# A two-tower recommendation kernel: layer 1 ahead of the crossed part of layer 2, and masks between two gates

### What is the reference?

```python
def dice(x, alpha):
    p = jax.nn.sigmoid(x)
    return p * x + (1.0 - p) * alpha * x

def din_attention(target, seq, length, p):            # seq: 2048 x 200 x 16, float32
    t = jnp.broadcast_to(target[:, None, :], seq.shape)
    inp = jnp.concatenate([t, seq, t - seq, t * seq], axis=-1)
    h = dice(inp @ p['aW1'] + p['ab1'], p['aal1'])     # 64 -> 16
    h = dice(h @ p['aW2'] + p['ab2'], p['aal2'])       # 16 -> 8
    score = (h @ p['aW3'] + p['ab3'])[..., 0]
    mask = jnp.arange(L, dtype=jnp.int32)[None, :] < length[:, None]
    score = jnp.where(mask, score, 0.0)
    return jnp.einsum('bl,bld->bd', score, seq)

pool1 = din_attention(target1_emb, seq1_emb, seq1_len, p)
pool2 = din_attention(target2_emb, seq2_emb, seq2_len, p)
emb = jnp.concatenate([user_emb, pool1, target1_emb, pool2, target2_emb], axis=1)
return mlp(emb, p)                                     # 80 -> 32 -> 16 -> 1
```

### What was edited?

Five things are moved, and no arithmetic is added or left out.

- TensorE: the first half of layer 1 now stands ahead of the crossed part.
- ScalarE: the two Silus of x2 no longer stand together. The second goes behind the Silu of layer 1's second half. The four weight spreads of a tile are split into two and two.
- VectorE: the mask of tile t+3 is made between the two gates of tile t, and not after the reductions. The head's parameters are prepared ahead of the loop, and not in slots 24 to 30.
- GpSimd: the product with the mask is two instructions of 400 columns, each waiting for its own gate, and not one of 800.
- SyncE: one late load of parameters (w32) is moved to the start, so that the head's parameters can be prepared there.

```diff
 # ScalarE
                         nc.scalar.activation(G1[:, s % TURN, a].rearrange("p (n m) -> p n m", n=2), x1[:, :, 0:W2C],
                                              ACT.Silu).then_inc(silu1_done, 1)
+                    if a == 0 and 1 <= s < NT - 1:
+                        spread_weights(s + 1, (2, 3))
+                    if s >= 1:
+
+                        t, b = s - 1, a
+                        if a == 0:
+                            act.wait_ge(x2_done, t + 1)
+                        if t >= 2:
+                            act.wait_ge(h2_done, 2 * t - 3 + b)
+                        nc.scalar.activation(G2[:, t % 2, b * W2C:b * W2C + W2C], x2[:, b, 0:W2C],
+                                             ACT.Silu).then_inc(silu2_done, 1)
                     if a == 1 and s + 2 < NT:
-                        spread_weights(s + 2)
-                    if a == 0 and s >= 1:
-                        t = s - 1
-                        act.wait_ge(x2_done, t + 1)
-                        if t >= 2:
-                            act.wait_ge(h2_done, 2 * t - 2)
-                        for b in range(2):
-                            nc.scalar.activation(G2[:, t % 2, b * W2C:b * W2C + W2C], x2[:, b, 0:W2C],
-                                                 ACT.Silu).then_inc(silu2_done, 1)
+                        spread_weights(s + 2, (0, 1))
...
 # VectorE
                 if t < NT:
                     if t >= 2:
-                        dve.wait_ge(hm_done, t - 1)
+                        dve.wait_ge(hm_done, 2 * t - 2)
                     for b in range(2):
                         half = slice(b * W2C, b * W2C + W2C)
+                        if b == 1 and t >= 1 and t + 3 < NT:
+
+                            if t >= 2:
+                                dve.wait_ge(sc_done, t - 1)
+                            mask(t + 3)
                         dve.wait_ge(silu2_done, 2 * t + b + 1)
                         nc.vector.scalar_tensor_tensor(
...
+                if s == 1:
+                    mask(2)
+                    mask(3)
...
-                if s == 1:
-                    for n in range(2, TURN):
-                        mask(n)
-                if 2 <= s and s + 3 < NT:
-
-                    mask(s + 3)
-                if 24 <= s < 31:
-                    head_parameters(s - 24)
...
 # GpSimd
-                pool.wait_ge(h2_done, 2 * t + 2)
                 if t >= TURN:
                     pool.wait_ge(sc_done, t + 1 - TURN)
-                nc.gpsimd.tensor_tensor(Hm[:, t % TURN], H2[:, t % 2], M2[:, t % TURN],
-                                        ALU.mult).then_inc(hm_done, 1)
+                for b in range(2):
+                    half = slice(b * W2C, b * W2C + W2C)
+                    pool.wait_ge(h2_done, 2 * t + b + 1)
+                    nc.gpsimd.tensor_tensor(Hm[:, t % TURN, half], H2[:, t % 2, half], M2[:, t % TURN, half],
+                                            ALU.mult).then_inc(hm_done, 1)
...
 # TensorE
             def slot(s, turn=None):
-                if 1 <= s <= NT:
-                    t = s - 1
-                    gated = [count(2 * t - 1, turn, 2 * TURN), count(2 * t, turn, 2 * TURN)] if t else None
-                    layer2_crossed(t, gated, turn)
                 if s < NT:
                     evacuated = count(2 * s, turn, 2 * TURN)
...
                     layer1(s, 0)
                 if 1 <= s <= NT:
                     t = s - 1
+                    gated = [count(2 * t - 1, turn, 2 * TURN), count(2 * t, turn, 2 * TURN)] if t else None
+                    layer2_crossed(t, gated, turn)
```

More of the change, by code:

```diff
@@ L46 @@
 T_HEAD = [0, NT // 2 - 2, NT // 2]
-S_LATE = list(range(13, 38))
+S_LATE = list(range(13, 37))
 HCOLS = [NU * t for t in T_HEAD]
@@ L293, in _ @@
                 load_x(t)
+            late_parameters(0)
             sp.wait_ge(zeroed, 2)
@@ L324, in _ @@
                     n = S_LATE.index(s)
-                    if n < 9:
-                        late_parameters(n)
+                    if n < 8:
+                        late_parameters(n + 1)
                     else:
-                        load_users(n - 9)
+                        load_users(n - 8)
             sp.wait_ge(y_ready, 2)
@@ L346, in _, with spread_weights @@
             nc.scalar.activation(warm[:], big[:, 0:1], ACT.Silu)
-            def spread_weights(t):
+            def spread_weights(t, blocks=range(4)):
                 act.wait_ge(wc_ready, t + 1)
@@ L352, in spread_weights @@
                     act.wait_ge(x2_done, t + 1 - TURN)
-                for g in range(4):
+                for g in blocks:
                     last = nc.scalar.activation(W[:, t % TURN, :, g, :], Wc[:, t % RS].rearrange("p (m n) -> p m n", m=3),
                                                 ACT.Identity, scale=big[:, C_G16 + g:C_G16 + g + 1])
-                last.then_inc(w_ready, 1)
+                if g == 3:
+                    last.then_inc(w_ready, 1)
             for t in range(2):
@@ L534, in _, with head_parameters @@
                                        lens_sel[:].rearrange("p b n g -> p (b n) g"), AX_X))
+            def head_parameters():
+                of = slice(A_M1, A_M2 + 1)
+                dve.wait_ge(w32_in, 16)
+                nc.vector.tensor_copy(al[:, A_M1:A_M1 + 1], w32[:, MH2 + 1:MH2 + 2])
+                chain(nc.vector.tensor_copy(al[:, A_M2:A_M2 + 1], w16[:, R_MAL2:R_MAL2 + 1]))
+                gate_scales(A_M1, A_M2 + 1)
+                nc.vector.tensor_scalar(W2m[:], w32[:, 0:MH2], beta[:, A_M1:A_M1 + 1], None, ALU.mult)
+                nc.vector.tensor_tensor(w3m[:], w16[:, R_MW3:R_MW3 + 1], beta[:, A_M2:A_M2 + 1], ALU.mult)
+                nc.vector.tensor_scalar(mb3h[:], b1r[:, AH1 + 1:AH1 + 2], 0.5, None, ALU.mult).then_inc(head_scaled, 1)
             for t in range(2):
                 mask(t)
[L539 to L560, removed]
+            head_parameters()
             def gate1_of_head(n):
@@ L892, in slot @@
                     t = s - 1
+                    gated = [count(2 * t - 1, turn, 2 * TURN), count(2 * t, turn, 2 * TURN)] if t else None
+                    layer2_crossed(t, gated, turn)
+                if 1 <= s <= NT:
+                    t = s - 1
                     crossed, activated = count(t + 1, turn, TURN), count(2 * t + 2, turn, 2 * TURN)
@@ L900, in slot @@
                     layer2(t)
-                    count(2 * s + 1, turn, 2 * TURN), count(s - 2, turn, TURN), count(s - 1, turn, TURN)
+                    count(2 * s + 1, turn, 2 * TURN), count(s - 2, turn, TURN)
                 if s < NT:
@@ L915, in slot @@
                     t = s - 2
-                    pooled_before, masked = count(t, turn, TURN), count(t + 1, turn, TURN)
+                    pooled_before, masked = count(t, turn, TURN), count(2 * t + 2, turn, 2 * TURN)
                     if t == 0:
```

### What does the profiler show before the change?

The page is one execution under the profiler, slowest core; times in us unless marked ns, Lnnn a source line. Parts: engine busy times, 40 slices in busy tenths (PEclk is TensorE's granted clock), DMA queues, the critical chain, the costliest instruction groups (busy, mean ns, idle before and its releaser), DMA issues.

```text
span 340.0 us, 24187 instructions
## 1 busy us (share of the span) xinstructions
PE 325.0 (96%) x10280; PEld 219.0 (64%) x10280; DVE 308.9 (91%) x1475; ACT 257.2 (76%) x523; POOL 178.8 (53%) x204
## 2 busy tenths in 40 slices
PE   4889998999999999999999999999999999999994
PEld 3546575667676677666767667676667666676552
DVE  5779797999999999999999999999999999999781
ACT  1358687888888888888888888888888888888511
POOL 0505365456655566555665666655566555564420
PEclk9999999999999999999999999999999999999995
DMA  6652445455555545665556555555455654455000
GB/s 198 226 142 90 162 144 195 149 159 184 194 198 175 165 168 185 197 191 150 165 186 199 175 153 172 188 195 186 150 170 178 196 187 168 159 176 190 3 4 1
DMA packets 20672, 55.02 MB, mean 162 GB/s; under 512 B 10516, under 2 KB 12180, under 8 KB 20636
## 3 DMA queue, kind: packets, MB, share of 16 engines
q1 hardware_dynamic: 19784, 54.16, 48.4%
q10 hardware_dynamic: 852, 0.47, 0.6%
HBM read 54.01 MB, written 0.60 MB: 161 GB/s over the span
## 4 chain that ended last, share of the span: by engine, by line
PE 91%; DVE 3%; ACT 2%; DMA 1%; issue 1%; SPq 0%; DVEq 0%; ACTq 0%
PE x L729 25%; PE x L754 20%; PE x L781 13%; PE sc L796 12%; PE x L722 7%; PE sc L790 6%; PE x L772 3%; DVE M L452 1%; PE x L822 1%; DMA w<-in_params 1%; ACT G L380 1%; PE sc L694 1%; PE x L698 1%; DVE H L592 1%; DMA cb<-C3a 0%
## 5 line engine op out<-in xcount | busy, mean ns | idle before, releaser
L673 POOL TENSOR_TENSOR Hm<-H,M 128x800 f32<-128x800 f32 x64 | 110.7, 1730 | 132.1 <-issue 103.1
L605 DVE CUSTOM_DVE_ANT_0 junk<-sc,X 128x200 f32<-128x200 f32 x512 | 151.6, 362 | 11.2 <-PE sc L796 4.5
L380 ACT ACTIVATE G<-x 128x800 f32<-128x800 f32 x128 | 107.2, 837 | 31.0 <-PE x L729 26.6
L729 PE MATMUL x<-X,W 64*32 64x200 f32 x4000 | 120.0, 334 | 0.6 <-issue 0.4
L754 PE MATMUL x<-X,W 64*32 64x200 f32 x2048 | 98.2, 348 | 0.9 <-DVE H L592 0.6
L354 ACT ACTIVATE W<-Wc,big 128x192 f32<-128x192 f32 x256 | 94.9, 445 | 5.4 <-POOL Wc L640 5.4
L729 PEld LDWEIGHTS x<-X,W 64*32 64x32 f32 x4000 | 91.3, 137 | 2.3 <-issue 1.5
L754 PEld LDWEIGHTS x<-X,W 64*32 64x32 f32 x2048 | 55.7, 142 | 42.8 <-issue 39.8
L592 DVE SCALAR_TENSOR_TENSOR H<-x,ratio,G 128x400 f32<-128x400 f32 x128 | 75.2, 629 | 6.2 <-ACT G L390 5.4
L390 ACT ACTIVATE G<-x 128x400 f32<-128x400 f32 x128 | 57.5, 502 | 25.9 <-PE x L781 25.9
L452 DVE TENSOR_SCALAR M<-iota,lens_at 128x200 bf16<-128x200 bf16 x256 | 71.3, 340 | 0.0
(11 more groups left out here) (106 smaller groups left out, 92.2 us busy)
## 6 DMA issues: line engine op xcount, KB each, us to landing
X<-in_tokens_t SPq DMA_DIRECT2D x64, 800.0 KB, 4.4
cb<-bias_parts SPq DMA_DIRECT2D x122, 3.0 KB
cb<-bias_parts SPq DMA_DIRECT2D x122, 1.5 KB
bias_parts<-C3a SPq DMA_DIRECT2D x2, 192.0 KB, 2.5
big<-in_cbig ACTq DMA_DIRECT2D x1, 333.5 KB, 3.1
tT<-in_targets SPq DMA_DIRECT2D x1, 256.0 KB, 3.7
UT<-in_heads SPq DMA_DIRECT2D x16, 8.0 KB, 2.7
bias_parts<-C3b SPq DMA_DIRECT2D x1, 192.0 KB, 2.8
```

What stands on the lines that cost most here:

```text
L380: nc.scalar.activation(G1[:, s % TURN, a].rearrange("p (n m) -> p n m", n=2), x1[:, :, 0:W2C], ACT.Silu).then_inc(silu1_done, 1)
L605: last = nc.vector.tensor_tensor_reduce(out=junk[:, u], in0=sc[:, 2 * c + a, b * L:b * L + L], in1=X[:, t % TURN, u * L:u * L + L], scale= ...
L673: nc.gpsimd.tensor_tensor(Hm[:, t % TURN], H2[:, t % 2], M2[:, t % TURN], ALU.mult).then_inc(hm_done, 1)
L729: last = mm(x1[at:at + 32, r, c * L:c * L + L], weights(t, r, u, m, m + 1), X[64 * r:64 * r + 64, t % TURN, u * L:u * L + L], start=False, ...
```

### What were the times without the change?

| | before |
|---|---|
| time, median of 3 runs | 342.96 us (341.27 to 343.28) |
| the profiled execution: its time | 341.8 us |
| its span | 340.0 us |
| PE busy | 325.0 us (96%) |
| DVE busy | 308.9 us (91%) |
| ACT busy | 257.2 us (76%) |
| POOL busy | 178.8 us (53%) |
| granted TensorE clock, mean | 0.986 |

### Faster or slower?

Slower: a run takes 14.6% more time than it did.

The changed kernel takes 392.23 us (391.75 to 393.51, four runs), against 342.5 us for the kernel before in the same comparison: a ratio of 1.146, with a 95% interval of 1.142 to 1.151. It is 50 us slower. The profiled execution took 392.42 us and has a span of 390.6 us.

The account below looks back on a forecast made before the run. VectorE was taken for the bound; of its idle time, about 0.2 us a slot, under half was to go: 0.08 us times 62 slots is 5 us, 343 - 5 = 338 us, between 333 and 344 with 8 chances in 10.

Parts of the forecast that it names:

- some overhead: GpSimd's product in two halves: the split costs GpSimd something, no size given, but GpSimd has room.
- The failed step: VectorE's slot: reductions 2.29, mask 1.16, gates 1.18 make 4.63 us needed, against about 4.7; only idle time can be won.
- the head's parameters ahead of the loop: VectorE: their preparation moves to where VectorE waits anyway, worth nothing much either way.
- The rival: Second Silu of x2, late behind layer 1, delays second gate: 0.15 us a slot, about 352 us; over 1% slower: 0.12.
- TensorE's wait: Crossed products: about 0.4 us a slot probably waiting for the second gate; layer 1's first half (0.86 us) fills it.

### Why was the prediction wrong?

The time was forecast at 338 us, a gain of 5 us; it is 392 us, a loss of 50 us. A "ring" below is a loop of waits through several engines: Silu of x2, first gate, second gate, crossed products, rest of layer 2, and the next Silu.

**The main cause: the masks between the gates, held up there by GpSimd's half product.** With the two Silus of x2 together again, as in the kernel before, and the rest changed, the kernel takes 357.9 us with the masks behind the reductions and 391.2 us with them between the gates: 33 of the 50 us. In the changed kernel itself, making GpSimd's product whole again (so that it starts behind both gates) took the time from 392.2 to 366.9 us, and putting the masks back behind the reductions took it to 366.1 us. Either edit removes the same cost. A slot's four masks take 1.43 us on the chain of waits, in place of 0.72 us undisturbed: one of them lasts 970 ns and ends within 0.1 us of the end of GpSimd's instruction of 1005 ns. The forecast set only "some overhead" on the halves, and said that GpSimd had room. It had: it was idle half the time. What it took was VectorE's time, and at the one place where that time lies in a ring of waits. The Trainium skill says of this, in "SBUF — State Buffer", section "SBUF: two separate sides", that VectorE and GpSimd share a pair of ports, an exclusive lock and "not a bandwidth split": a VectorE instruction in a two-port mode, or one with two inputs from SBUF, and an instruction of GpSimd shut each other out, and whichever starts first holds the pair to its end. The trace agrees with it, 970 ns for 264 ns where GpSimd started first; that the masks run in such a mode is an inference from this.

**The failed step: that what a slot needs is the sum of VectorE's work.** The forecast took VectorE for the bound because it was busy 45.61 of 47 us, added up 4.63 us of work a slot, and concluded that an order that removes none of it can win only its idle time, with no price for where in the slot that work stands. But a nearly full engine need not be the bound, and a ring of waits can be longer than the work of any engine in it. With only GpSimd's halves and the head's parameters ahead of the loop kept, the masks got shorter, VectorE had 12.6 us less to do, and the kernel gained 0.3%. And when the masks were only moved between the gates in the kernel before, with no work added and the masks at 272 ns each, it took 381 us in place of 342. Moved from ahead of the first gate to between the two, the masks' 0.72 us entered the ring. That ring was already about as long as the slot: it measured 5.38 us with the masks in it, so 4.66 us without, against slots of about 4.7 us.

**The rival was the right ring by the wrong link.** The way to a slower kernel was said to come from the second Silu, standing late behind layer 1, with 0.15 us a slot and 352 us in all. That ring is the one that closed, but the mask held it. The late Silu costs 8 us where the masks are out of the way (366.1 against 357.9 us), which is about what was said of it, and 1 us in the changed kernel (392.2 against 391.2 us).

**TensorE's wait was seen rightly, its removal was not.** The crossed products (sixteen in a slot, and not the eight that the forecast counted; the sixteen that are not crossed take 0.34 us) took 0.73 us, of which about 0.4 us was put down to waiting. Layer 1 ahead of them did remove that: they take 0.36 us. The forecast then gave layer 1's new place no cost. It has two: the rest of layer 2 now follows the crossed products directly and waits 0.18 us for them, which costs another 0.19 us, as the way of products from start to end is not hidden at a stop; and a stop of 0.05 + 0.19 us stands where layer 1 waits for ScalarE to let go of x1. 0.61 us are added for 0.37 us saved. TensorE's order alone cost 16.7 us (357.9 against 341.3 us, with the masks and the Silus as in the kernel before).

**Right:** the head's parameters ahead of the loop and GpSimd's overhead as such are worth nearly nothing; with only these two kept, the kernel takes 341.3 us, ratio 0.997.

So the account is 16.7 us for TensorE's order, 33.3 us for the masks with the halves, 1 us for the late Silu in their presence; the two parts kept give 1 us back. That adds up to the loss of 50 us. The shares belong to this order of undoing, since the masks' cost overlaps with the Silu's. How much the masks would cost with TensorE's new order, the Silus together and GpSimd's product whole was not run.

### What carries over to other kernels?

Before moving work on an engine, write down the ring through it, from a buffer's release to its next release, with durations from the chain of waits. In a ring without slack, what stands between two links costs about its full length even where the engine's total stays the same; outside the ring, or in a link that waits for something else anyway, it can cost nothing. When you split an instruction to start half of it earlier, ask what runs on the other engines at the new time: here the early half on GpSimd stopped a mask on VectorE. When you put independent work between producer and consumer, check which other pair on that engine it used to separate.

### What did the runs show of the hardware?

- A bf16 mask of 128x200 on VectorE took 0.26 us alone and 0.97 us where it started beside GpSimd's product of 128x400 (1.0 us). The reductions on VectorE, float32 with one input from PSUM, run beside GpSimd's products in all the kernels and did not grow: 356 ns in the kernel after, 362 ns in the one before. In the kernel before the masks had 340 ns on average, as they met GpSimd's two products for the users' weights there (around 206.4 us four of them took 261 to 543 ns); in the runs where few of them met GpSimd's work they had 272 to 278 ns.
- Four undisturbed masks take 0.72 us on the chain though each is recorded with 0.26 us: neighbours overlap.
- GpSimd's product cost 1730 ns for 800 columns (kernel before) and 2 x 955 ns in two halves (the run with only the halves and the head's parameters kept), so the split itself costs 0.18 us.
- After a wait, the chain books 0.36 us for eight bf16 products of 64x32 by 400 columns on TensorE, against 0.17 us in a running stream, at a granted clock of 1.00 (2.4 GHz) either way. The Trainium skill's "TensorE: Matmul & The Clock Gate", section "Step-by-step: what each phase is for", has the last products' way through the array overlap with the next ones' in a stream and not in isolation; this trace agrees in kind, with 0.19 us for each stop.
